# Local attention: score products on quarter tiles, bank by bank, with the query norms in the exponential's scale

### What is the reference?

```python
h = shift_token(x); q, k, v = jnp.split(h @ wqkv, 3, axis=-1)      # to heads
q = l2norm(q) * qs;  k = l2norm(k) * ksc
q, k = rotary_xpos(q, k)
# each window of 64 queries sees its own window of keys and the one before
sim = jnp.einsum('bhwid,bhwjd->bhwij', bq * QK_SCALE, bk)
sim = jnp.where((i < j) | (i > j + WINDOW) | (j == -1), -jnp.finfo(sim.dtype).max, sim)
o = jnp.einsum('bhwij,bhwjd->bhwid', jax.nn.softmax(sim, axis=-1), bv)
x = x + o @ wo
```

### What was edited?

The queries are kept plainly transposed (`qT`), and each score product covers one head and one window: 64 rows by 64 columns of the array, 128 moving columns, sixteen per tile instead of eight. The heads in the lower 64 partitions fill the first bank, those in the upper 64 the second; each bank has its own wait for the exponentials of the tile before, its own signal, its own maxima and its own four exponentials. The query's inverse root is no longer multiplied into q but goes into the exponential's scale and, on DVE, into the negated maximum. TensorE's order within a step changes (value projection, output product, rotated transposes, value product, query and key projection). `oT` is evacuated by ScalarE instead of DVE; the shifted value tile `vx` is filled by a DMA instead of ScalarE; DVE's rotation takes two instructions per half instead of three; `qbd`'s two copies become one of `qT`; `stat` has four buffers.

```diff
-        self.stat = self.many("stat", 2, 64)
-        self.qbd = self.many("qbd", 2, LP * 2 * P)
+        self.stat = self.many("stat", 4, 64)
+        self.qT = self.many("qT", 2, LP * P)
...
+            n = s - 5
+            if 0 <= n < T:
+                k, half = T * l + n, slice(0, WIN) if n % 2 else slice(WIN, P)
+                sp.wait_ge(self.s_vc, k + 1)
+                after(sp, self.s_o, k - 3 if n % 2 else k - 2)
+                sp.dma_start(self.vx[n // 2 % 2][half, :], self.vt[n % UNROLL][half, :]).then_inc(self.s_vx[n % 4], 16)
...
+    def scores(self, pe, pair, e, x, u, b):
+
+        rows, at = slice(LD * e, LD * e + LD), P * (LP * e + pair)
+        ky = self.kTr[b % 2][rows, S * pair:S * pair + S].rearrange("p (w k) -> p w k", k=WIN)
+        own, other = local_keys(2 * u + x)
+        if other is None:
+            ky = ky[:, own:own + 1, :].broadcast_to([LD, 2, WIN])
+        elif other < own:
+            ky = ky[:, other:own + 1, :][:, ::-1, :]
+        else:
+            ky = ky[:, own:other + 1, :]
+        dst = self.ps_s[WIN * x:WIN * x + WIN, at:at + P].rearrange("p (w k) -> p w k", k=WIN)
+        return pe.matmul(dst, self.qT[u][rows, P * pair + WIN * x:P * pair + WIN * x + WIN], ky, start=False, stop=(pair == LP - 1))
...
             n = s - 5
             if 0 <= n < T:
                 k, u, b = T * l + n, n % 2, n // 2
-                pe.wait_ge(self.s_qc, 2 * k + 2)
+                pe.wait_ge(self.s_qc, k + 1)
                 pe.wait_ge(self.s_kc, k + 1)
-                after(pe, self.s_e, 8 * k)
-                for i in range(2):
-                    pe.matmul(ps_s[:, 512 * i:512 * i + 512], g.ident16, g.lmask[:, u, :].unsqueeze(1).broadcast_to([P, 2, 2 * P]),
+                for e in range(2):
+                    after(pe, self.s_e, 8 * (k - 1) + 4 * e + 4)
+                    pe.matmul(ps_s[:, 512 * e:512 * e + 512], g.ident16, g.lmask[:, u, :].unsqueeze(1).broadcast_to([P, LP, P]),
                               start=True, stop=False)
-                    for c in range(4):
-                        pair, x = 2 * i + c // 2, c % 2
-                        at = P * (2 * pair + x)
-                        ky = self.kTr[b % 2][:, S * pair:S * pair + S].rearrange("p (w k) -> p w k", k=WIN)
-                        own, other = local_keys(2 * u + x)
-                        if other is None:
-                            ky = ky[:, own:own + 1, :].broadcast_to([P, 2, WIN])
-                        elif other < own:
-                            ky = ky[:, other:own + 1, :][:, ::-1, :]
-                        else:
-                            ky = ky[:, own:other + 1, :]
-                        m = pe.matmul(ps_s[:, at:at + P].rearrange("p (w k) -> p w k", k=WIN), self.qbd[u][:, at:at + P], ky,
-                                      start=False, stop=(c == 3))
-                m.then_inc(self.s_s, 1)
+                    for pair in range(LP):
+                        for x in range(2):
+                            m = self.scores(pe, pair, e, x, u, b)
+                    m.then_inc(self.s_s, 1)
...
+                after(pe, self.s_vc, k)
+                after(pe, self.s_oc, k - 3)
+                self.project_h(pe, ps_b[:, :], n, 1024).then_inc(self.s_v, 1)
...
+                pe.wait_ge(self.s_nq, k + 1)
+                after(pe, self.s_ec, k - 1)
+                for i in range(2 * LP):
+                    if i == LP:
+                        pe.wait_ge(self.s_n, 4 * k + 4)
+                    m = pe.transpose(ps_t[:, P * i:P * i + P], self.rot[n % 2][:, P * i:P * i + P], g.ident)
+                m.then_inc(self.s_t, 1)
+            n = s - 7
+            if 0 <= n < T:
+                k, u, b = T * l + n, n % 2, n // 2
+                pe.wait_ge(self.s_ec, k + 1)
+                if u:
+                    pe.wait_ge(self.s_vx[n % 4 - 1], 16 * (k // 4 + 1))
+                    pe.wait_ge(self.s_vx[n % 4], 16 * (k // 4 + 1))
+                after(pe, self.s_oc, k)
+                pe.wait_ge(self.s_vc, min(k + 4, T * l + T))
...
+            n = s - 2
+            if 0 <= n < T:
+                k = T * l + n
+                pe.wait_ge(self.s_hc, k + 1)
+                pe.wait_ge(self.s_hr, k + 1)
+                for i in range(2):
+                    after(pe, self.s_sq, 2 * (k - 1) + i + 1)
+                    after(pe, self.s_r, 4 * (k - 1) + 2 * i + 2)
+                    self.project_h(pe, self.ps_qk[:, 512 * i:512 * i + 512], n, 512 * i).then_inc(self.s_qk, 1)
+
+    def exponentials(self, act, l, n, e):
+
+        if 0 <= n < T:
+            k, stat = T * l + n, self.stat[n % 4]
+            after(act, self.s_et, k - 1)
+            act.wait_ge(self.s_mx, 5 * k + 2 * e + 2)
+            for pair in range(LP):
+                i, h = LP * e + pair, 48 + 2 * pair + e
+                act.activation(self.e[n % 2][:, P * i:P * i + P], self.ps_s[:, P * i:P * i + P], ACT.Exp,
+                               bias=stat[:, 24 + i:25 + i], scale=stat[:, h:h + 1], accum_out=stat[:, 8 + i:9 + i]).then_inc(self.s_e, 1)
...
+            n = s - 4
+            if 0 <= n < T:
+                k, u, b = T * l + n, n % 2, n // 2
+                act.wait_ge(self.s_v, k + 1)
+                after(act, self.s_o, k - 3)
+                after(act, self.s_vx[n % 4], 16 * (k // 4))
+                act.activation(self.vt[n % UNROLL][:, :], ps_b[:, :], ACT.Copy).then_inc(self.s_vc, 1)
+            self.exponentials(act, l, s - 5, 0)
+            n = s - 4
+            if 0 <= n < T:
+                k, u, b = T * l + n, n % 2, n // 2
+                act.wait_ge(self.s_t, k + 1)
+                after(act, self.s_s, 2 * (k - 1))
+                act.activation(self.kTr[b % 2][:, :].rearrange("p (r t) -> p r t", t=S)[:, :, P * u:P * u + P],
+                               ps_t[:, 512:1024].rearrange("p (r t) -> p r t", t=P), ACT.Copy).then_inc(self.s_kc, 1)
+            self.exponentials(act, l, s - 5, 1)
+            n = s - 7
+            if 0 <= n < T:
+                k = T * l + n
+                act.wait_ge(self.s_o, k + 1)
+                after(act, self.s_y, k - 1)
+                act.activation(self.oT[n % 2][:, :], ps_b[:, :], ACT.Copy).then_inc(self.s_oc, 1)
...
-                if u:
-                    act.activation(self.vx[b % 2][0:WIN, :], ps_b[0:WIN, :], ACT.Copy).then_inc(self.s_vx[1], 1)
-                else:
-                    after(act, self.s_vx[0], k // 2 - 1)
-                act.activation(self.vt[n % UNROLL][:, :], ps_b[:, :], ACT.Copy).then_inc(self.s_vc, 1)
-            n = s - 5
-            if 0 <= n < T and n % 2 == 0:
-                k, b = T * l + n, n // 2
-                act.wait_ge(self.s_vc, k + 1)
-                after(act, self.s_o, k - 2)
-                act.activation(self.vx[b % 2][WIN:P, :], self.vt[n % UNROLL][WIN:P, :], ACT.Copy).then_inc(self.s_vx[0], 1)
...
+    def maxima(self, v, l, n, e):
+
+        if 0 <= n < T:
+            k, st = T * l + n, self.stat[n % 4]
+            v.wait_ge(self.s_s, 2 * k + e + 1)
+            v.tensor_reduce(st[:, 4 * e:4 * e + 4], self.ps_s[:, 512 * e:512 * e + 512].rearrange("p (r k) -> p r k", k=P), AX_X,
+                            ALU.max, negate=True).then_inc(self.s_mx, 1)
+            v.wait_ge(self.s_mx, 5 * k + 2 * e + 1)
+            v.wait_ge(self.s_n, 4 * k + 2)
+            v.tensor_tensor(st[:, 24 + 4 * e:28 + 4 * e], st[:, 4 * e:4 * e + 4],
+                            st[:, 48:56].rearrange("p (r e) -> p e r", e=2)[:, e, :], ALU.mult).then_inc(self.s_mx, 1)
...
+            lo = 2 * LD * u + LD * i
+            cos_, sin_ = self.rtab[:, lo:lo + LD], self.rtab[:, nt + lo:nt + lo + LD]
+            v.tensor_tensor(out1, qk, cos_.unsqueeze(1).broadcast_to([P, LH, LD]), ALU.mult).then_inc(self.s_r, 1)
+            swapped = qk.rearrange("p h (o d) -> p h o d", o=2)[:, :, ::-1, :]
+            v.tensor_tensor(out2.rearrange("p h (o d) -> p h o d", o=2), swapped,
+                            sin_.rearrange("p (o d) -> p o d", o=2).unsqueeze(1).broadcast_to([P, LH, 2, LD // 2]), ALU.mult)\
+                .then_inc(self.s_r, 1)
 
     def vector(self, v, l):
...
+            self.rotate(v, l, s - 3, 0)
+            self.maxima(v, l, s - 5, 0)
...
-            if 0 <= n < T:
-                k = T * l + n
-                v.wait_ge(self.s_o, k + 1)
-                after(v, self.s_y, k - 1)
-                v.tensor_copy(self.oT[n % 2][:, :], self.ps_b[:, :]).then_inc(self.s_oc, 1)
...
+            self.maxima(v, l, s - 5, 1)
+            n = s - 4
+            if 0 <= n < T:
+                k = T * l + n
+                v.wait_ge(self.s_t, k + 1)
+                after(v, self.s_s, 2 * (k - 1))
+                v.tensor_copy(self.qT[n % 2][:, :], ps_t[:, 0:512]).then_inc(self.s_qc, 1)
+            self.rotate(v, l, s - 3, 1)
...
-                for e in range(2):
```

(190 more changed lines are left out.)

6 lines of the change are left out of this document (1 added, 5 removed).

### Where does the old version spend its time?

One profiled execution on the slowest core, in us unless ns is written; L12 is line 12 of the kernel. 1 busy time (PEld: TensorE's weight loads), 2 busy tenths in 40 slices (PEclk: granted clock), 3 DMA queues, 4 the chain that ended last, 5 costly groups with the idle time before them and its releaser, 6 DMA issues.

```text
span 1403.1 us, 32333 instructions
## 1 busy us (share of the span) xinstructions
PE 1211.3 (86%) x10768; PEld 1050.1 (75%) x10768; DVE 1120.5 (80%) x2622; ACT 874.9 (62%) x2445; POOL 877.2 (63%) x1070
## 2 busy tenths in 40 slices
PE   5588774799999994984999999977979999899997
PEld 3466553688888884983788888867966777699997
DVE  3799995899999972775899999946878998488887
ACT  1376662577777772553777777744547777466664
POOL 0567763999999971325999999933346664233342
PEclk9699996999999997996999999998979999899999
DMA  6100000000000001111000000001110000000000
GB/s 166 50 1 2 1 1 15 8 9 9 10 9 9 4 1 47 32 29 23 9 9 9 9 9 8 2 2 30 30 48 2 2 2 1 2 15 13 13 12 14
DMA packets 59411, 23.36 MB, mean 17 GB/s; under 512 B 49093, under 2 KB 57074, under 8 KB 59250
## 3 DMA queue, kind: packets, MB, share of 16 engines
q1 hardware_dynamic: 55296, 19.22, 5.8%
q10 hardware_dynamic: 3954, 2.09, 0.6%
HBM read 10.81 MB, written 2.10 MB: 9 GB/s over the span
## 4 chain that ended last, share of the span: by engine, by line
PE 58%; DVE 18%; issue 9%; ACT 7%; POOL 3%; SPq 2%; DMA 2%; ACTq 1%; DVEq 0%; POOLq 0%
PE a_ps_s L769 7%; PE m_ps_h L1191 7%; PE m_ps_y L1201 6%; DVE x_e L622 5%; DVE x_stat L619 5%; PE a_ps_b L803 4%; PE a_ps_t L813 4%; PE a_ps_t L787 4%; PE f_ps_y L1064 3%; PE a_ps_a L832 3%; PE f_ps_g L1073 3%; PE f_ps_a L1078 3%; ACT a_e L865 3%; ACT x_qhh L531 2%; PE a_ps_s L756 2%
## 5 line engine op out<-in xcount | busy, mean ns | idle before, releaser
L999 POOL TENSOR_TENSOR a_stat<-a_stat,small 128x16 f32<-128x16 f32 x64 | 186.9, 2921 | 5.3
L865 ACT ACTIVATE a_e<-a_ps_s,a_stat 128x128 f32<-128x128 f32 x512 | 179.6, 378 | 4.0 <-DVE a_stat L928 3.1
L769 PEld LDWEIGHTS a_ps_s<-a_kTr,a_qbd 128*128 128x128 f32 x1024 | 137.6, 195 | 4.3
L769 PE MATMUL a_ps_s<-a_kTr,a_qbd 128*128 128x128 f32 x1024 | 137.6, 278 | 0.0
L1009 POOL TENSOR_TENSOR a_e<-a_e,a_stat 128x1024 f32<-128x1024 f32 x64 | 121.4, 1897 | 23.7 <-DVE a_stat L959 23.7
L1003 POOL TENSOR_TENSOR a_rot<-a_rot,a_stat 128x1024 f32<-128x1024 f32 x64 | 121.8, 1903 | 5.0
L865 ACT ACTIVATION_READ_ACCUMULATOR a_e<-a_ps_s,a_stat 128x1 f32 x512 | 111.7, 218 | 0.0
L972 DVE TENSOR_TENSOR a_rot<-a_ps_qk,a_rtab 128x512 f32<-128x512 f32 x128 | 87.9, 687 | 28.3 <-ACT a_sq L872 28.3
L517 ACT ACTIVATE x_e<-x_e 128x1024 f32<-128x1024 f32 x64 | 67.8, 1060 | 68.0 <-DVE x_e L622 68.0
L995 POOL TENSOR_TENSOR a_rot<-a_rot 128x512 f32<-128x512 f32 x64 | 82.5, 1289 | 42.8 <-DVE a_rot L975 42.3
L858 ACT ACTIVATE a_eT<-a_ps_t 128x1024 f32<-128x1024 f32 x64 | 65.5, 1023 | 59.9 <-PE a_ps_t L787 59.9
(11 more groups left out here) (166 smaller groups left out, 3688.2 us busy)
## 6 DMA issues: line engine op xcount, KB each, us to landing
a_h<-y SPq DMA_DIRECT2D x64, 32.0 KB
f_h<-y SPq DMA_DIRECT2D x64, 32.0 KB
out_dram<-x SPq DMA_DIRECT2D x32, 64.0 KB, 1.5
a_h<-y SPq DMA_DIRECT2D x64, 31.8 KB
f_h<-y SPq DMA_DIRECT2D x64, 31.8 KB
wqkv<-in_L_ffn_wqkv_dram SPq DMA_DIRECT2D x2, 768.0 KB, 4.4
w<-in_L_ffn_w_dram SPq DMA_DIRECT2D x2, 768.0 KB, 5.0
c_ctx2T<-in_ctxT_dram SPq DMA_DIRECT2D x2, 512.0 KB, 3.2
```

What stands on the lines that cost most here:

```text
L769: m = pe.matmul(ps_s[:, at:at + P].rearrange("p (w k) -> p w k", k=WIN), self.qbd[u][:, at:at + P], ky, start=False, stop=(c == 3))
L865: act.activation(self.e[n % 2][:, P * i:P * i + P], self.ps_s[:, P * i:P * i + P], ACT.Exp, bias=stat[:, i:i + 1], accum_out=stat[:, 8 + i ...
L999: p.tensor_tensor(t[:, 48:64], t[:, 32:48], g.neg_half.broadcast_to([P, 16]), ALU.pow).then_inc(self.s_n, 1)
```

### What were the times without the change?

| | |
|---|---|
| median of 3 runs | 1403.48 us (1401.6 to 1405.2) |
| profiled execution | its own time 1405.5 us, span of its instructions 1403.1 us |
| busy, share of the span | TensorE 86%, DVE 80%, GpSimd 63%, ScalarE 62% |
| mean granted TensorE clock | 0.941 |

### Faster or slower?

Slower: a run takes 2.4% more time than it did.

The changed kernel takes 1439.21 us (median of 4 runs, 1438.34 to 1440.11) against 1404.34 us beside it: ratio 1.0243, interval 1.0226 to 1.0259. It is slower by 35 us, where 15 us less was forecast.

A forecast was written before the change was run, and what follows sets the result against it. TensorE was taken as the limit in the local layers, busy 214.2 of 220 us. With scores unchanged, about 0.23 us less idle time for each of 64 tiles, 15 us, gave 1388 us, range 1360 to 1424.

The forecast's parts named there:

- The 8.76 us that the prediction took for one tile: Local layers: the value product returns after 8.76 us, one tile's time; 64 tiles make some 560 of 1403 us.
- about 1 was forecast: DVE and GpSimd, near TensorE's period before, get about 1 us of room per tile from moved and dropped work.
- the 0.23 that the prediction had put down: TensorE's idle 5.8 us in some 25 tiles, 0.23 us a tile, taken as the gain: 15 us over 64 tiles.
- the kind of wait that was forecast to shrink: Waits that finer banks and the new order leave on TensorE should shrink, as DVE and GpSimd get room.
- With full overlap the scores stay at 1.78 us: Score products on TensorE: 32 quarter-array records overlap in neighbouring pairs, so a tile still takes 1.78 us, not 3.56 serially.
- The value products' ratio of 1.6: Score products overlapping only as far as value products do would take 2.2 us a tile, 0.45 more.
- The rotation's wait: Second projection half waits for DVE's rotation after the copy of qT; may cost some of the gain, no separate size.
- The way to slower: Quarter products overlap only like value products and the rotation's wait stands: 0.3 us a tile net, 1422 us; slower overall 0.28.

### Why was the prediction wrong?

**Main cause.** The change made TensorE's lap, the time from one tile's value product to the next, longer: 9.20 us instead of 8.71, though the score products themselves need no more of TensorE's time. Two things lengthen it: the changes of the array's shape around two separate score banks, 0.52 us a tile, and a wait of the second half of the query and key projection for DVE, 0.34. Against them stands a saving of 0.38. With the products put back on the whole array the kernel took 1418.0 us, with DVE's rotation of the key half moved ahead of its copy of the queries 1420.2, against 1439.2. Behind both lies a third lap, at 8.91 us, through ScalarE's exponentials, which the per-row scale had made longer; it is why both edits together gained hardly more than either (1416.8 us), and why the two with a constant scale on top gave 1378.1.

**What held.** TensorE led the chain of waits before, but for some 17 of 175 us that ran through ScalarE and DVE, and it leads it after. (The 8.76 us that the prediction took for one tile is the longer of two laps that take turns; the mean is 8.71.) DVE and GpSimd were relieved, by 0.74 and 0.84 us a tile where about 1 was forecast. And the saving was real: with whole-array products, the early rotation and the constant scale the lap is 8.33 us, 0.38 below that of the kernel before, more than the 0.23 that the prediction had put down. From start to start, 0.23 of it is the gap behind the second score group and at the token transpose, where in those 17 us the chain comes back to TensorE from DVE's addition to the residual; that is the kind of wait that was forecast to shrink. Most of the rest lies around the value product, whose place in the order changed. The forecast 0.23 was itself a sum of idle time that was partly something else: some 0.12 of it (2.5 us over twenty tiles) stood directly behind the value product, where the array changes from 64 columns to 128.

**The step that failed: "With full overlap the scores stay at 1.78 us".** The overlap itself came as reckoned: within a bank, pairs of quarter products start 0.109 us apart, 0.055 a record, so that 32 records are 1.74 us. What the prediction put at nothing is what stands between the rounds. The mask product of each bank uses the whole array, the score products a quarter, so TensorE changes shape four times per tile around the scores. Compared with the whole array, masks and scores went from 2.22 to 2.59 us and the token transpose behind them from 0.11 to 0.26: 0.52 us a tile, 0.26 for each round in the quarter shape. The sign was in the trace of before: the value products, on half the columns, had a load idle for 0.17 us ahead of them and 0.23 behind. The Trainium skill says so too: its page "TensorEngine Tiling (Array Packing)", section "Tiling Modes", states that changing the tiling mode, not just the tile, drains TensorE. The trace agrees, with 0.23 us before the first quarter load and 0.17 us after the last one. The value products' ratio of 1.6, from which the prediction feared a poor overlap, came in part from such passages too: read record by record, their pairs start 0.058 us apart, 0.029 a record.

**The rotation's wait was named, but not sized.** The prediction said that it "may cost some of" the gain. DVE waits for the rotated transposes, copies the queries, and then rotates the key half in two instructions of 0.68 us; TensorE has only the value product and the first projection half to do meanwhile. The wait is 0.34 us a tile, more than the whole forecast gain of 0.23. The kernel before gives an estimate near it: three DVE instructions of 0.69 us each make 2.06, against 1.08 for the value product and 0.69 for half the projection, 0.29 us too late. With the 0.52, TensorE's lap rises by 0.86 us over 8.33.

**The third lap was left out.** The query's inverse root, which GpSimd no longer multiplies into the queries, went into ScalarE as a per-row scale, at 108 ns an exponential (378 to 486). ScalarE was idle enough for that, but the exponentials lie on a lap: transposes, evacuation, exponentials, reciprocal, normalization, transposes. With a constant scale alone the kernel stayed at 1436.4 us, so this is no cause of the 35 us by itself; it sets the floor of 8.91 us under every repair that leaves it. The Trainium skill's page "ScalarE: Activation LUTs", section "What ACT_TABLE_LOAD costs", states that each per-partition pointer operand adds about 93 ns to an activation; here removing it took 86 ns off, and adding it with the other edits 108 on. From start to start it is 92 (0.342 to 0.434 us). The change also put two evacuations into this lap, of the values ahead of the exponentials and of the keys between their two halves, some 0.48 us each from start to start, where the eight had followed the evacuation of the probabilities directly. No run moved these.

**The way to slower** that the prediction named, poor overlap of the quarter products together with the rotation's wait, had the second half right and the first wrong. Its 1422 us is 17 short.

**What stays open.** No run has the correct scores with the changes of shape, the rotation's wait and the per-row scale all gone; 1378.1 us belongs to a kernel that sums two heads' scores and leaves the query's norm out of the softmax. With both mask products first and the scores correct, the kernel took 1426.7 us; that edit was not tried together with the early rotation. Some 4 of the 35 us lie outside the steady stretch and were not followed.

### What carries over to other kernels?

Count how often the array changes between whole and partial shape, not only how long the partial products are: here one round in the quarter shape cost 0.26 us more than the same work on the whole array. Running both banks in one round took the score products from 2.04 to 1.52 us. When engines are nearly balanced, work out each closed lap through the in-order engines before moving work; a repair is worth only the distance to the next lap (0.29 us here, for either of two), and a cost that alone moves at most some 3 us may move 39 once the others are gone.

### What did the runs show of the hardware that was not expected?

A round of products of 64 rows by 64 columns between products on the whole array cost 0.26 us more than the same work on the whole array, though pairs of them that differ only in their columns started 0.109 us apart, as much as one record of 128 by 128 takes (0.111). And with both masks ahead of all score products, the products on the other half of the rows ran beside the first without slowing either: 32 records started within 1.32 us, where 16 of one half need 0.82.
